# Second sequence's padded keys of two heads a group written by VectorE and ScalarE instead of by DMA; last sums by token tile; gated units kept whole

### What is the reference?

```python
x = x + L0_attn(layernorm(x)); x = x + L0_ffn(layernorm(x))
# L1_attn: 16 heads of 8 columns
qkv = x @ W_qkv + b_qkv
attn = softmax(einsum('bqhe,bkhe->bqhk', q, k)) / sqrt(128)
x = x + einsum('bihv,bvhd->bihd', attn, v).reshape(B, N, E) @ W_out + b_out
# L1_ffn: 32 experts of 64 columns, and a shared one of 128; cw holds the 4 chosen weights of a token
y = sum_e cw[:, e] * ((silu(xf @ w1[e] + b1[e]) * (xf @ w3[e] + b3[e])) @ w2[e] + b2[e])
z = silu(xf @ sw1 + sb1) * (xf @ sw3 + sb3) @ sw2 + sb2
x = x + y + z
```

### What was edited?

For the second sequence the keys of the first two heads of each group are no longer copied by DMA. VectorE (head 0) and ScalarE (head 1) write the whole 128 rows of two groups at a time, multiplied by a column that is 1 in the head's 32 rows and 0 elsewhere; that column is made once by a reduction of the identity matrix. The area is then zeroed for the other two heads only. The gated units of the first sequence go into the area of the first expert layer's second weights, which holds all 16. The second sequence's `down1` adds up each token tile in a PSUM bank of its own and takes its last unit tile by tile, and the last sum and the store are made by token tile. The orders of the pieces are new on all engines.

```diff
 TENSOR_ORDER = (
...
-    "max1*2 up0*2 max1*2 down0 max1 down0 max1 down0*2 exp1*2 again1 max1*2 exp1 max1 again1 exp1 turn3 max1 "
-    "exp1*2 qkv1*2 again1 exp1*2 out1 exp1 fill1 exp1*2 out1 exp1*2 fill1*2 exp1 out1 exp1 max1 exp1 max1 fill1 "
-    "max1 out1 max1*2 token1 max1 again1 max1 exp1 max1 attn1 exp1 max1 exp1 again1 max1 exp1 project1 exp1 "
-    "max1*2 exp1 out1 max1 exp1 again1 exp1 max1*2 turn4 exp1*2 max1 out1 logits1 exp1 again1 exp1 up1 exp1 out1 "
-    "exp1*3 up1 out1 up1 token1 cw1 up1 attn1 up1 project1 up1*2 down1 up1*2 turn4 up1*2 logits1 up1 down1 up1 "
-    "down1 up1 down1*2 up1*2 down1 up1*2 down1 up1*3 cw1 up1*6 down1 up1*5 down1*5 up1*2 down1*5")
+    "again1 max1 up0 max1 down0 up0 max1*2 down0 max1 down0 max1*2 down0*2 exp1*2 again1 max1*3 exp1*2 turn3 "
+    "again1 exp1 max1 exp1 qkv1*2 again1 exp1*2 out1 exp1*2 fill1*2 exp1*2 out1 exp1*2 out1 max1 exp1 max1 exp1 "
+    "fill1*2 max1*2 out1 max1 again1 token1 max1 exp1*2 max1*2 exp1 attn1 exp1 max1 again1 max1 project1 exp1 "
+    "max1 exp1 max1 out1 max1 exp1*2 again1 max1*2 turn4 exp1*2 max1 out1 logits1 exp1*2 again1 up1 exp1*2 up1 "
+    "exp1*2 out1 up1 out1 token1 up1 cw1 attn1 up1 project1 up1*4 turn4 up1*2 logits1 up1 down1 up1*2 down1 up1 "
+    "down1 up1 down1 up1*2 down1 up1 down1*2 up1*2 cw1 up1*5 down1 up1*5 down1*2 up1*2 down1 up1 down1*7")
...
+        own_rows = sb("own_rows", [P, HPG])
...
-        gated = stage[:, :, :].rearrange("p n c -> p (n c)")[:, 0:2 * NG1 * S]\
-            .rearrange("p (x j s) -> p x j s", x=NG1, j=2)
-        gated_B = probs[:, :].rearrange("p (x j s) -> p x j s", x=UNITS - 1, j=2)
+        gated = [area.rearrange("p (x j s) -> p x j s", x=UNITS - 1, j=2)
+                 for area in (w2_0[:, :, :].rearrange("p c d -> p (c d)"), probs[:, :])]
...
+        def down_out(s, t):
+            return (bank[3] if s == 0 else bank[7] if t == 0 else bank[1])[:, t * D:(t + 1) * D]
...
-                for s in range(NS):
+                for s in range(1):
                     sp.wait_ge(alone_zeroed[s], 16 * len(alone_area[s]))
...
                 for s in range(NS):
-                    sp.wait_ge(y_ready, s + 1)
-                    sp.dma_start(out[:, s], xres[:, s]).then_inc(y_stored, 16)
+                    for t in range(T):
+                        sp.wait_ge(y_ready, T * s + t + 1)
+                        sp.dma_start(out[:, s, t], xres[:, s, t]).then_inc(y_stored, 16)
...
                 def scores1(u):
-                    pe.wait_ge((alone_ready if j < HPG // 2 else alone_more)[s][g // 2], 16 * HPG // 2)
+                    if s and j < HPG // 2:
+                        pe.wait_ge(alone_second if j else alone_first, g // 2 + 1)
+                    else:
+                        pe.wait_ge((alone_ready if j < HPG // 2 else alone_more)[s][g // 2], 16 * HPG // 2)
...
                 def down1(x):
-                    for j, c in enumerate(chunks):
-                        for t in range(T):
-                            last = n == UNITS - 1 and j == 1 and t == T - 1
-                            mm = pe.matmul(bank[(3, 7)[s]][:, t * D:(t + 1) * D], h1T[:, x % 4, j, t * P:(t + 1) * P],
-                                           w2_1[:, c, :], start=(n == 0 and t == 0), stop=last, skip_group_check=True)
+                    by_chunk = [(j, c, t) for j, c in enumerate(chunks) for t in range(T)]
+                    if n == UNITS - 1:
+                        by_chunk.sort(key=lambda jct: jct[2])
+                    for j, c, t in by_chunk:
+                        last = n == UNITS - 1 and j == 1 and (s == 1 or t == T - 1)
+                        mm = pe.matmul(down_out(s, t), h1T[:, x % 4, j, t * P:(t + 1) * P],
+                                       w2_1[:, c, :], start=(n == 0 and (s == 1 or t == 0)), stop=last, skip_group_check=True)
+                        if s and n == UNITS - 1 and j == 1 and t == 0:
+                            mm.then_inc(tile_done, 1)
...
+                def alone_by_act(n):
+                    act.wait_ge(rows_known, 1)
+                    act.wait_ge(hid0_psum, NS * C0 // 2)
+                    act.wait_ge(turned1_out, 4 + 2 * n + 1)
+                    act.activation(k_alone(1, 1)[:, 2 * n:2 * n + 2, :], turn1[1][1][:, 2 * n:2 * n + 2, :].bitcast(F32),
+                                   ACT.Copy, scale=own_rows[:, 1:2]).then_inc(alone_second, 1)
...
-                    for area in alone_area[s]:
+                    for area in alone_area[s] if s == 0 else [alone_area[s][0][:, HPG // 2 * G1 * S:]]:
...
                 def gate(q):
-                    elif s:
-                        dve.wait_ge(group_psum, NS * G1)
-                        dst = gated_B[:, n - 1, j, :]
                     else:
-                        dst = gated[:, x % NG1, j, :]
-                        if weighed_before(x) >= NG1:
-                            dve.wait_ge(hid1_ready, weighed_before(x) - NG1 + 1)
+                        dve.wait_ge(*((group_psum, NS * G1) if s else (exp_out, NS * E0)))
+                        dst = gated[s][:, n - 1, j, :]
...
+                def alone_by_dve(n):
+                    dve.wait_ge(hid0_psum, NS * C0 // 2)
+                    dve.wait_ge(turned1_out, 4 + 2 * n + 1)
+                    dve.tensor_scalar(k_alone(1, 0)[:, 2 * n:2 * n + 2, :], turn1[1][1][:, 2 * n:2 * n + 2, :].bitcast(F32),
+                                      own_rows[:, 0:1], None, ALU.mult).then_inc(alone_first, 1)
+
                 def last_sum(s):
-                    dve.wait_ge(down1_done, UNITS * (s + 1))
-                    dve.tensor_tensor(xres[:, s], by_token(bank[(3, 7)[s]], D), xres[:, s], ALU.add)\
-                        .then_inc(y_ready, 1)
+                    for t in range(T):
+                        if s and t < T - 1:
+                            dve.wait_ge(tile_done, 1)
+                        else:
+                            dve.wait_ge(down1_done, UNITS * (s + 1))
+                        dve.tensor_tensor(xres[:, s, t], down_out(s, t), xres[:, s, t], ALU.add).then_inc(y_ready, 1)
...
+                        dve.tensor_reduce(own_rows[:, :], ident[:, :].rearrange("p (j r) -> p j r", j=HPG), AX_X,
+                                          ALU.add).then_inc(rows_known, 1)
```

More of the change, by code:

```diff
@@ L83 @@
 TENSOR_ORDER = (
[L84 to L87, removed]
[10 rows of a table removed]
-SCALAR_ORDER = (
-    "highw*2 ropek highw high highw high values high foldo exps*2 scale exps scale*2 exps foldo scale exps*2 "
-    "scale exps*2 scale*2 exps*2 scale*2 exps values exps scale pair scale*2 exps scale exps*3 pair scale*3 "
-    "exps*3 scale exps pair scale*2 exps scale exps scale*2 exps*2 pair exps scale*2 exps scale exps scale exps "
[4 rows of a table removed]
@@ L108 @@
-VECTOR_ORDER = (
[L109 to L114, removed]
[8 rows of a table removed]
+    "foldw*2 xT0 foldw roped*2 foldw roped*2 foldo values foldo roped scores foldo roped scores foldo roped "
@@ new lines @@
+    "scores xT0 turnp roped turnp*2 roped scores turnp roped scores turnp roped outs turnp roped scores turnp*2 "
+    "values scores turnp roped scores turnp roped turnp outs turnp roped scores turnp roped scores turnp roped "
+    "turnp outs turnp*2 roped scores*2 turnp roped turnp outs turnp roped turnp*2 scores*2 project0*2 scores "
[10 rows of a table added]
+SCALAR_ORDER = (
+    "highw ropek highw*2 high highw high values foldo high exps*2 scale exps scale*2 exps scale exps*2 foldo "
+    "scale exps*2 scale exps scale exps scale*2 exps values exps scale pair scale exps scale exps*2 scale exps "
+    "scale pair scale exps*2 scale*2 exps*2 scale*2 pair exps*2 scale exps scale*2 exps scale pair scale exps "
+    "scale exps scale exps*2 scale pair exps scale exps*2 pair scale langs0 scale exps scale*2 experts0 pair "
[4 rows of a table added]
@@ new lines @@
+VECTOR_ORDER = (
+    "side0*3 sumw side0*3 sumw*2 spin sum spin sumw spin sum spin low side1 low sum spin side1*2 low max*2 spin "
+    "inv max side1 spin inv max side1 inv side1 max probT spin inv probT max spin inv probT max spin max inv "
+    "probT inv max inv spin max probT inv probT spin max probT inv max probT max*2 spin inv probT max inv probT "
+    "max spin inv*2 probT*2 spin max inv probT spin inv max*2 probT max inv probT spin inv probT inv probT spin "
+    "rows1 max*3 inv max spin inv probT*2 inv probT spin inv probT max inv probT inv max*3 inv side0*2 max*2 "
[9 rows of a table added]
@@ L124 @@
 POOL_ORDER = (
[L125 to L128, removed]
+    "root0 loww*3 sum high loww root1 low load0 sum*2 high*2 low sum low scale high low foldo sum*2 high foldo "
@@ L129 @@
+    "high low scale sum high low sum*2 low low1*3 high low1 high scale low*2 sum high low sum*2 low1 scale sum "
+    "high*2 low*2 low1 high sum low low1 scale sum high low sum high*2 low low1*2 sum high low low1 scale low1 "
```

(44 more changed lines are left out.)

### What did one profiled run look like?

The page is one execution under the profiler, slowest core; times in us unless marked ns, Lnnn a source line. Parts: engine busy times, 40 slices in busy tenths (PEclk is TensorE's granted clock), DMA queues, the critical chain, the costliest instruction groups (busy, mean ns, idle before and its releaser), DMA issues.

```text
span 229.5 us, 5481 instructions; the slowest of 8 cores (228.0 to 229.5 us)
## 1 busy us (share of the span) xinstructions
PE 219.6 (96%) x1878; PEld 195.0 (85%) x1878; DVE 172.8 (75%) x527; ACT 146.5 (64%) x378; POOL 78.4 (34%) x130
## 2 busy tenths in 40 slices
PE   8799999999999989999999999899999898999995
PEld 6688878778887779999999999876787588999995
DVE  4879998998979844664678157991798998998772
ACT  2548999999879971589533646558577835545410
POOL 5659999999968702000010140001110001000000
PEclk9999999999999999999999999999999999999999
DMA  5899970020348697011530120731100009501950
GB/s 114 247 94 302 347 285 0 3 91 0 97 146 275 202 197 168 1 26 74 156 139 0 40 54 0 246 124 49 46 0 4 0 10 232 136 0 43 234 121 23
DMA packets 7272, 24.84 MB, mean 108 GB/s; under 512 B 1813, under 2 KB 3246, under 8 KB 6478
## 3 DMA queue, kind: packets, MB, share of 16 engines
q1 hardware_dynamic: 5950, 15.16, 25.3%
q0 software_dynamic: 1120, 9.24, 13.4%
q10 hardware_dynamic: 176, 0.09, 0.2%
HBM read 23.12 MB, written 0.33 MB: 102 GB/s over the span
## 4 chain that ended last, share of the span: by engine, by line
PE 79%; DVE 13%; DMA 3%; issue 2%; SPq 1%; ACT 1%; DVEq 0%
PE bank L726 13%; PE bank L543 10%; PE bank L538 9%; PE bank L540 8%; PE bank L539 8%; PE bank L916 7%; PE bank L670 7%; PE bank L634 5%; PE bank L788 3%; PE bank L682 3%; DMA probs<-in_lora_w 3%; PE bank L817 2%; PE bank L831 2%; DVE rope_area L1375 1%; DVE probs L1402 1%
## 5 line engine op out<-in xcount | busy, mean ns | idle before, releaser
L1096 ACT ACTIVATE h_area<-bank,b 128x256 f32<-128x256 f32 x64 | 25.8, 474 | 22.1 <-PE bank L540 14.7
L726 PE MATMUL bank<-w,h_area 128*128 128x128 f32 x256 | 32.5, 276 | 0.0
L1055 ACT ACTIVATE probs<-bank,nmax 128x256 f32<-128x256 f32 x64 | 29.4, 471 | 3.3 <-DVE nmax L1426 1.8
L726 PEld LDWEIGHTS bank<-w,h_area 128*128 128x128 f32 x256 | 30.6, 192 | 0.2
L1134 ACT ACTIVATE k_area<-bank,b 128x256 f32<-128x256 f32 x34 | 16.0, 474 | 21.5 <-PE bank L540 21.4
L1184 POOL TENSOR_TENSOR rstd<-var,minus_half 128x2 f32<-128x2 f32 x8 | 5.6, 704 | 69.3 <-DVE var L1344 69.3
L538 PE MATMUL bank<-xT_l,w_h 128*128 128x256 f32 x88 | 26.2, 297 | 0.0
L1062 ACT ACTIVATE probs<-probs,rsums 128x256 f32<-128x256 f32 x56 | 24.8, 507 | 0.7 <-DVE rsums L1437 0.6
L540 PE MATMUL bank<-xT_h,w_h 128*128 128x256 f32 x88 | 24.8, 282 | 0.0
L1113 ACT ACTIVATE probs<-bank 128x512 f32<-128x512 f32 x32 | 18.3, 599 | 7.0 <-PE bank L817 6.3
L1426 DVE TENSOR_REDUCE nmax<-bank 128x2 f32<-128x512 f32 x32 | 21.2, 681 | 0.6 <-PE bank L634 0.4
(11 more groups left out here) (221 smaller groups left out, 572.2 us busy)
## 6 DMA issues: line engine op xcount, KB each, us to landing
w_h<-in_w POOLq DMA_DIRECT2D x1, 2176.0 KB, 11.5
stage<-in_w SPq DMA_DIRECT2D x4, 544.0 KB, 5.0
stage<-in_w SPq DMA_DIRECT2D x4, 512.0 KB, 7.1
w<-in_w SPq DMA_DIRECT2D x1, 2048.0 KB, 20.0
w_0h<-in_w POOLq DMA_DIRECT2D x1, 2048.0 KB, 13.9
w_0l<-in_zeros POOLq DMA_DIRECT2D x1, 2048.0 KB, 10.6
w_0l<-cw_rows SPq DMA_DIRECT2D x8, 256.0 KB, 5.8
wqkv<-in_zeros POOLq DMA_DIRECT2D x1, 1536.0 KB, 10.0
```

The costliest lines, as they stand in the source:

```text
L726: mm = pe.matmul(bank[4 + ee % 2][:, t * D:(t + 1) * D], hT[:, (ee % 2) * 4 + c, t * P:(t + 1) * P], w2_0[:, 4 * (ee % E0) + c, :], start= ...
L1055: act.activation(prob[:, i % 4, t, :], s_bank(i)[:, t * S:(t + 1) * S], ACT.Exp, bias=nmax[:, i % 4, t:t + 1], accum_out=psums[:, i % 4, t ...
L1096: act.activation(hT[:, c % 8, :], bank[n % 2][:, c % 2 * S:(c % 2 + 1) * S], ACT.Gelu, bias=b1_0[:, c % C0:c % C0 + 1]).then_inc(hid0_read ...
```

### How fast was the old version?

| | |
|---|---|
| median of 3 runs | 231.24 us (231.18 to 231.29) |
| the profiled execution | 231.52 us, its span on the slowest core 229.5 us |
| spans of the 8 cores | 228.0 to 229.5 us |
| granted TensorE clock, mean of a core | 0.999 to 1.000 of 2.4 GHz |
| TensorE, matmuls | busy 219.6 us, 96% |
| VectorE | busy 172.8 us, 75% |
| ScalarE | busy 146.5 us, 64% |
| GpSimd | busy 78.4 us, 34% |
| DMA | 24.84 MB, mean 108 GB/s |

### Did it help?

Slower: a run takes 0.73% more time than it did.

The changed kernel takes 233.11 us (median of 5 runs, 231.85 to 234.63) against 231.24 us before (231.18 to 232.38). The ratio is 1.0073, with a 95% interval of 1.0049 to 1.0098: slower by 0.7%, where 230.2 us and a gain were forecast. The profiled execution took 234.63 us, its span on the slowest core 232.8 us.

The account below looks back on a forecast made before the run. The prediction took TensorE, busy almost without a break, to bound the stretch the change touches. Gains of 0.4 (keys), 0.5 (gated units) and 0.1 us (tail) summed to 1.0 us: 230.2 us, range 229.0 to 231.5, chance of faster 0.62.

Parts of the forecast that it names:

- the strongest way to a slower kernel: ScalarE's two extra copies fall between exponentials TensorE waits for, 1.4 us, and the rearranged first layer opens holes, 0.6 us.
- The other part of that case: Second sequence's keys: ScalarE's two extra copies, 1.4 us, fall between exponentials that TensorE waits for.
- the worst case of 233.2 us: ScalarE's extra copies (1.4 us) and new first-layer holes (0.6 us) both show, with nothing gained; slower given chance 0.19.
- Its milder form: Half of the slower case's 1.4 and 0.6 us shows; stated as 231.9 us.
- Keys without DMA: Second sequence's first keys ready some 1.5 us sooner; half of TensorE's holes of 155 and 175 us gained, 0.4 us.
- 1.49 us of holes from three stretches: TensorE's idle time in the 5 us from 155, 175 and 190 us: 0.30 + 0.54 + 0.65 us.
- Gated units kept whole: More gate and up products run ahead of the first weighted one, closing most of the hole of 190 us: 0.5 us.
- The tail: At the end, two half-width sums, the first starting two matmuls earlier, and two stores: 0.1 us gain at most.

### Why was the prediction wrong?

**The main cause.** A gain of 1.0 us, to 230.2 us, was forecast; measured were 233.11 us beside 231.24 us. The new order of GpSimd's pieces blocks VectorE where TensorE is waiting for it. In the first layer VectorE splits the transposed input for the experts by a cast and a subtraction that read SBUF. The new order puts the issue of three large DMAs and three subtractions of GpSimd's beside them; the cast grows from 0.30 to 0.91 us and the subtraction from 0.43 to 1.62 us, and TensorE stands still for 1.61 us. Reading the split from PSUM instead, all else unchanged, took the changed kernel from 232.80 to 230.37 us, 0.5% under the kernel before, 231.51 us beside it (ratio 0.9951, 0.9935 to 0.9968). So the blocked split costs 2.4 us and the rest of the change brings 1.1 us. Moving only GpSimd's issue of the three DMAs behind its three subtractions did nearly the same: 230.97 us beside 231.69 us. How much of it is the cast and how much the subtraction was not separated.

**How the 2.4 us come about.** About 1.5 us are the wait itself: in the profiled executions the cores that kept their clock spanned 229.3 us on average with it (229.1 to 229.5) and 227.9 us with the split read from PSUM (227.3 to 228.6). The rest goes with the clock: over the four runs of the changed kernel beside that one, cores that lost clock spanned 1.0 us more on average than those that kept it (230.4 and 229.4 us). After the wait TensorE's granted clock fell from 2.4 to 1.2 GHz on three and on four of eight cores in the two profiled executions of the changed kernel; from the start of the subtraction to the first expert product such cores needed 6.4 to 6.6 us in the first of the two, and those at full clock 4.95 us. The metric is the slowest core, so it is enough that some core of a run is hit. With a wait of 2.53 us, made in the kernel before by GpSimd's order alone, seven of eight cores fell and the time was 235.87 us.

**The step that failed: the sum had no term for the first layer.** Its three terms, keys, gated units and tail, all lie in the second layer; what the new orders would do to the first was put at nothing in it, and came to 2.4 us. The prediction did name, as the strongest way to a slower kernel, that the rearranged first layer might open holes, but gave them 0.6 us and did not look where GpSimd's new order would meet VectorE's critical pieces. The other part of that case, 1.4 us for ScalarE's two extra copies between exponentials, did not show: they take 0.72 us each, and from 144 us on TensorE's only wait for ScalarE on core 0 is one of 0.66 us at 184 us, some 20 us behind them. So the worst case of 233.2 us lies near the measured 233.11 us by chance. Its milder form was also added up wrongly: half of 1.4 + 0.6 us over 231.24 us is 232.2 us, not 231.9.

**Keys without DMA: 0.4 us forecast.** The hole of 0.30 us ahead of the second sequence's first score product is gone, and VectorE's pieces took 0.52 us each, not 0.7. But the prediction counted 1.49 us of holes from three stretches and left out one of 0.91 us at 149 us, where TensorE waits for VectorE's maxima; with the new orders it is 1.46 us, at 150 us. On core 0, from 144 us to that score product, TensorE was idle for 16.85 - 15.33 = 1.52 us before and is for 16.44 - 14.82 = 1.62 us now, so nothing was won there in sum. The product comes 80.72 us behind the first expert product, where it was 82.15, but 0.5 us of that is won in the first layer (see below), and the way from it to the end has grown from 68.62 to 69.03 us.

Behind the 1.46 us one, two, one and two of eight cores lost clock in the four profiled executions with all or nearly all new orders in place. In the kernel before, with 0.91 us, none did; but with the first layer's orders put back TensorE waits the same 1.46 us on all eight cores, and none did there either. So the length of this wait alone does not decide it. No run took the hole away, so its price is open.

**Gated units kept whole: 0.5 us forecast.** The hole of 0.65 us ahead of the first weighted product closed, but on some cores 0.2 to 0.4 us stands in its place a little later, and the hole of 0.54 us near 180 us became 0.66 us at 184 us. Over 144 to 200 us of core 0 the idle time did not shrink: 56.00 - 52.95 = 3.05 us before, 56.00 - 52.78 = 3.22 us after. The sums of these 56 us, before and after (us, busy time of each engine):

```profile
sum 56.00, PE 52.95 PEld 43.74 DVE 46.29 ACT 35.68 POOL 4.14; mean PE 3.78 PEld 3.12 DVE 3.31 ACT 2.55 POOL 0.30
sum 56.00, PE 52.78 PEld 43.80 DVE 47.16 ACT 37.14 POOL 4.14; mean PE 3.77 PEld 3.13 DVE 3.37 ACT 2.65 POOL 0.30
```

Neither this term nor that of the keys was isolated by a run.

**The tail: at most 0.1 us forecast.** From the start of the last product to the end of the span it was 2.95 us and is 2.67 us: 0.28 us. The half sums take 0.29 us, as estimated. What the prediction did not count is that a store of half the size lands sooner: the median from issue to landing was 3.2 us for the stores of 128 KB and is 2.6 us for those of 64 KB.

**The sum of 1.0 us came out, but by luck.** From the first product of the first expert layer to the end core 0 needed 229.47 - 78.70 = 150.77 us, and now 229.47 - 79.72 = 149.75 us: the 1.0 us forecast, and as it happens the amount by which that product starts later. It is not made of the forecast terms. About 0.5 us is a hole of 0.59 us at 82 us, in the first expert layer, where TensorE waited for a copy of VectorE's; the new orders closed it (80 to 84 us of core 0, before and after; the first number behind the comma is TensorE's busy time, 3.41 and 3.93 of 4.00 us):

```profile
80.00:84.00 4.00, 3.41 (x28) 2.39 (x28) 3.06 (x13) 3.26 (x8) 0.63 (x1) 1.00 1.11 255
80.00:84.00 4.00, 3.93 (x34) 3.04 (x34) 3.72 (x17) 3.97 (x10) 0.85 (x1) 1.00 0.95 253
```

Another 0.3 us is the tail. The two terms that were to bring 0.9 us show no less idle time, and some 0.4 us lies within what the profile counts as TensorE's busy time (144.46 us before, 144.07 after) and is not explained. With the first layer's orders and GpSimd's put back, the kernel took 230.77 us beside 231.69 us, a gain of 0.9 us for the rest of the change; in its profiled execution, which at 231.92 us lay above that median, core 0 needed 150.9 us for the same way, so which part of the change brings this gain is open.

### What carries over to other kernels?

When a change reorders an engine that is off the critical path, look at what its instructions now stand beside, not only at what they wait for: GpSimd was busy for a third of the span, and moving its DMA issue past three of its instructions was worth about 1% of the time. Where an instruction takes several times what its twins of the same form take elsewhere in the trace, ask what held it: here it was blocked, not slow; where VectorE has such a critical piece beside GpSimd work, it can read from PSUM while the data still stand there, which here made 0.41 us of 1.62 us. A stretch in which a hole closed is not yet a gain: here the holes of three stretches shrank by 1.37 us, while the idle time of the 56 us around them grew by 0.17 us. And a wait of TensorE is priced with the clock that may fall behind it, not by its length alone.

### What did the runs show of the hardware?

- VectorE's subtraction of two 128x256 SBUF inputs took 0.41 to 0.44 us elsewhere in the traces, 1.62 us beside GpSimd subtractions in the changed kernel, and 3.84 us in the kernel before with the three DMAs issued just ahead of GpSimd's five subtractions; there it outlasted all five (3.45 us) though it began 0.1 us ahead of them. With one input in PSUM it took 0.41 us beside the same five. A VectorE operation of only 128x8 with both inputs in SBUF, next in line there, took 1.25 us in place of 0.17.
- The Trainium skill, SBUF — State Buffer, section "Who interferes with whom", states that a VectorE instruction with two SBUF inputs contends with a GpSimd instruction that reads SBUF, and that one with at most one SBUF input, outside the two-port modes, does not. The runs agree: 1.62 and 3.84 us against 0.41 us. The Trainium skill, same page, section "Summary: rules for kernel authors", has the second of the two to issue blocked until the first finishes. Here the measurements differ: the subtraction that took 3.84 us began first and was held through five GpSimd instructions of 0.7 us each.
- VectorE does not always lose. In the kernel before, the same subtraction began within a row of five GpSimd subtractions and took 0.43 us, and the GpSimd one beside it took 0.92 us where its neighbours took 0.73 to 0.77; in the changed kernel with GpSimd's DMA issue moved behind its subtractions, VectorE's took 0.41 us. What decides who goes first was not tested.
- The cast from SBUF took 0.91 us beside GpSimd's DMA issues in the changed kernel, 0.47 us beside GpSimd's subtractions once these issues were moved behind them, and 0.29 us beside one DMA issue in the kernel before with these DMAs issued early. From PSUM it took 0.41 us, which is slower than the 0.30 us of the cast from SBUF when nothing is in its way.
- After waits of 1.61 us three and four of eight cores had half the clock for a while, after 2.53 us seven, after the 1.46 us at 150 us one or two, and in one kernel with the same 1.46 us none, with all cores of a run executing the same instructions.
